# VectorE's share of the edge passes of a four-layer graph network, written out instead of looped

## The diff under test

A new helper runs a body as many times as there are steps, with plain integers for the step, the place in the ring and the round. VectorE's programs of the row projections, the four kinds of edge pass and the feed-forward block use it in place of the loop helpers. The operations, buffers and semaphores stay, and so do the programs of the other engines; tile numbers are still loaded at run time.

```diff
+def written_out(n, ring, body):
+
+    for j in range(n):
+        body(j, j % ring, j // ring)
...
@@ project_rows @@
-                in_rounds(dve, NT // B, 2, body)
+                written_out(NT // B, 2, body)
@@ score_pass @@
-                in_rounds(dve, NG, HOTS, body)
+                written_out(NG, HOTS, body)
@@ value_pass, relation_pass @@
-                in_rounds(dve, NG, RING, body)
+                written_out(NG, RING, body)
@@ gat_pass @@
-                in_steps(dve, NG, STEPS, LAG + 3, body)
+                written_out(NG + LAG + 3, STEPS, body)
```

## The computation

```python
x = _layernorm(x + _L0_gnn_ref(x, edge_index, edge_attr_32, ...))      # attention, 8 heads, and feed-forward
x = _layernorm(x + _L1_gnn_ref(x, edge_index))                         # 5 hops of A_hat @ h
x = _layernorm(x + _L2_gnn_ref(x, edge_index, W1, ..., W2, ...))       # two _gat_conv, 4 heads and 1
x = _layernorm(x + _L3_gnn_ref(x, edge_index, edge_type_8, ...))       # 8 relations

def _gat_conv(x, src, dst, W, a_src, a_dst, bias, heads, ch, concat):
    h = (x @ W).reshape(n, heads, ch)
    alpha_s = jnp.einsum('nhc,hc->nh', h, a_src)
    alpha_d = jnp.einsum('nhc,hc->nh', h, a_dst)
    e = jax.nn.leaky_relu(alpha_s[src] + alpha_d[dst], NEG_SLOPE)
    m = jax.ops.segment_max(e, dst, num_segments=n)
    ex = jnp.exp(e - m[dst])
    denom = jax.ops.segment_sum(ex, dst, num_segments=n)
    alpha = ex / (denom[dst] + EPS)
    out = jax.ops.segment_sum(h[src] * alpha[:, :, None], dst, num_segments=n)
    ...
```

## Baseline

| | |
|---|---|
| median of 3 runs | 9501.28 us (9490.69 to 9504.94) |
| profiled execution, its own time | 9504.73 us |
| its span | 9502.4 us |
| busy: PE, PEld | 6854.3, 5196.2 us |
| busy: DVE, ACT, POOL | 4824.0, 3132.2, 4348.2 us |
| DVE instructions counted | 17111 |
| instruction queue q14 | 344 packets, 2.82 MB |
| mean granted TensorE clock | 0.724 of full speed |

### One profiled run, no edit

How to read it: one execution, slowest core, us unless ns; L and a number is a source line. 1 busy time by engine, 2 the same in 40 slices (tenths; PEclk the granted TensorE clock), 3 DMA queues, 4 the chain that set the end, 5 groups by cost and what they waited for, 6 DMA issues and landing times. The chain is left out here.

```text
span 9502.4 us, 169445 instructions
## 1 busy us (share of the span) xinstructions
PE 6854.3 (72%) x40368; PEld 5196.2 (55%) x40369; DVE 4824.0 (51%) x17111; ACT 3132.2 (33%) x8262; POOL 4348.2 (46%) x4441
## 2 busy tenths in 40 slices
PE   5447676699651899999999946666557777577774
PEld 5136666577531565656565635555445555267774
DVE  5546666555555433333332255555655555644444
ACT  1024444477420000000000036666356666033332
POOL 1667777477664000000000046666367776067775
PEclk9656666699875999999999955555555555766666
DMA  3568888533100455555555422222232223212223
GB/s 104 92 171 257 257 259 255 119 79 78 45 0 14 160 184 178 184 181 184 177 183 180 172 43 48 47 47 46 32 58 50 50 50 46 110 51 51 51 51 48
DMA packets 584435, 1043.82 MB, mean 110 GB/s; under 512 B 168420, under 2 KB 413524, under 8 KB 549074
## 3 DMA queue, kind: packets, MB, share of 16 engines
q1 hardware_dynamic: 397602, 742.43, 24.1%
q0 software_dynamic: 155168, 284.37, 13.6%
q10 hardware_dynamic: 31248, 13.00, 0.8%
HBM read 851.64 MB, written 187.79 MB: 109 GB/s over the span
## 5 line engine op out<-in xcount | busy, mean ns | idle before, releaser
L1808 PE MATMUL ps_o<-hop_parts,hop_adj 128*128 128x384 bf16 x12985 | 2164.2, 327 | 238.3 <-DVEq L1843 238.3
L1808 PEld LDWEIGHTS ps_o<-hop_parts,hop_adj 128*128 128x128 bf16 x12985 | 1274.3, 98 | 1088.8 <-DVEq L1843 226.7
L1006 POOL TENSOR_TENSOR ln_l_rstd<-ln_l_var,minus_half 128x50 f32<-128x50 f32 x4 | 33.5, 8366 | 2617.3 <-DVE ln_l_var L991 2617.3
L2014 POOL DMA_INDIRECT g2p_got<-table_g,src_idx x832 | 812.3, 976 | 484.2 <-issue 214.5
L2014 POOL DMA_INDIRECT g1p_got<-table_g,src_idx x832 | 801.2, 963 | 465.1 <-issue 215.7
L1456 POOL DMA_INDIRECT r_got<-table_r,rel_idx x832 | 812.8, 977 | 437.1 <-issue 223.9
L1060 POOL DMA_INDIRECT a_got<-table_vq,src_idx x832 | 823.6, 990 | 409.6 <-issue 238.5
L730 POOL DMA_INDIRECT adj_dram<-t_val,t_idx x782 | 818.9, 1047 | 279.5 <-issue 250.2
L953 ACT COPY g1w_t<-ps_t 128x512 f32<-128x512 f32 x5 | 2.9, 585 | 2621.4 <-PE ps_t L937 2621.4
L2157 DVE TENSOR_TENSOR gat_sums<-gat_sums,ps_o 128x132 f32 (+1 forms) x1560 | 454.4, 291 | 628.5 <-issue 473.0
L1847 DVE TENSOR_REDUCE hop_total<-ps_o 128x128 f32<-128x384 f32 x265 | 147.8, 558 | 1216.2 <-PE ps_o L1818 1089.4
(11 more groups left out here) (509 smaller groups left out, 13975.0 us busy)
## 6 DMA issues: line engine op xcount, KB each, us to landing
hop_adj<-adj_dram SPq DMA_DIRECT2D x265, 1568.0 KB, 6.8
adj_dram<-zeros SPq DMA_DIRECT2D x53, 1568.0 KB
acc<-key_dram SPq DMA_DIRECT2D x208, 256.0 KB, 4.1
rows_dram<-a_got SPq DMA_DIRECT2D x208, 256.0 KB, 4.6
v_rows<-rows_dram SPq DMA_DIRECT2D x208, 256.0 KB
table_r<-rel_o SPq DMA_DIRECT2D x50, 512.0 KB, 2.6
a_got<-table_vq,src_idx POOLq DMA_INDIRECT x832
g1p_got<-table_g,src_idx POOLq DMA_INDIRECT x832
```

Source lines behind the costliest of these rows:

```text
L1808: last = pe.matmul(bank(at), adj[slot][:, s * P:(s + 1) * P], rows(hop, s), start=(s == 0), stop=(s == TILES - 1 and extra))
L2014: pool.indirect_dma_start(got[:, j % STEPS, u, :], None, table, bass.IndirectOffsetOnAxis(ap=m.src_idx[:, c:c + 1], axis=0)).then_inc(s_ga ...
```

## Measured

New time over old: 0.9839, so faster.

The kernel takes 9346.48 us (median of four runs, 9336.89 to 9354.88) against 9499.62 us for the kernel before in the same comparison: a ratio of 0.9839, 95% interval 0.9822 to 0.9856, or 153 us (1.6 per cent) less; the interval lies wholly below 1. The profiled execution took 9336.89 us, with a span of 9335.3 us, 167.1 us under the span before.

What follows compares the result with a forecast made beforehand. VectorE, with its waits, and GpSimd, issuing row gathers, were taken to alternate as the limit. Terms of 64 + 10 + 35 + 25 + 10 + 5, about 150 us off 9501.28, gave 9352 us, between 9270 and 9480.

Steps and rivals of the forecast that it cites:

- the path: VectorE's stall at the jump back: 5.86 us with nothing to wait for, while TensorE waits 4.72 us for VectorE.
- the score pass: Score pass, whose gathers and spills load the DMA engines heavily: 10 us less.
- the value pass: Value pass: 25 us less of 248.4 us lost before VectorE's additions; tile-number loads stay and GpSimd's scatter runs almost as long.
- the small terms, Feed-forward, projections and the relation pass: Feed-forward and projections: 5 us less together; relation pass, held by gathers: nothing.
- Jumps back: First graph-attention pass: the jump costs 4.3 us in each of 15 VectorE loop iterations, 64 us.
- The first graph-attention pass: First graph-attention pass: 64 us less from jumps, plus 10 us from plain rounds.
- 10 us for constants: Plain rounds of the first graph-attention pass: 10 us less as addresses and wait values become constants.
- The second graph-attention pass: Second graph-attention pass: 35 us less, with a stall nearer 4 us and gathers closer to the limit.
- the near limit: Second graph-attention pass: 832 gathers keep GpSimd busy for 812.3 us, before its gaps.
- The danger named: Score, value and two graph-attention passes: code fetches stall VectorE 0.8 us in 208 groups, 666 us; slower had chance 0.13.

## Review

### Why the prediction was right, and where only its sum was

The forecast was 9352 us, and 9346.48 us was measured. What held is the path: VectorE's time between its operations was on it, and removing that made the kernel faster. That the sum came within 6 us is luck. In the two profiled executions the score pass gave 82 us more than forecast, and the value pass, the two graph-attention passes and the small terms together 65 us less, so the errors largely cancelled.

**Main cause of the outcome: register work in the score pass.** With its loop, VectorE's sequencer computed addresses and wait values in registers in every step, and that work stood in line with its operations; one line's computations alone were 576 of 76 ns, 43.8 us, and all of VectorE's register and branch records in the pass 161.5 us. Written out, most are constants, and 57.4 us are left. The pass fell from 1216 to 1125 us. This is shown: with the score pass alone written out the kernel took 9409.31 us against 9499.53 us, 90 of the 153 us that the whole change gave, and with its code in a row but index and addresses still in registers the pass stayed at 1221 us. The forecast gave this pass 10 us, on the ground that its gathers and spills load the DMA engines. That is the term that failed: the load was taken for a limit, but the DMA engines' busy share of 0.83 rose to 0.89 at the same bytes once VectorE was faster. The idle time without a releaser before VectorE's operations in that pass, 292 us before and 139 us after, would have pointed there beforehand, though not to the size, since nearly half of it stayed.

**Jumps back, the mechanism that the forecast put first, made less than half of the gain.** With no jump back taken in the score pass and the two graph-attention passes, but all register work kept, the kernel took 9432.15 us against 9496.05 us for the kernel before beside it, 64 us less.

**The first graph-attention pass: right.** VectorE's stall of 5.86 us once in twelve groups was taken for the price of the jump, and 64 us plus 10 us for constants were forecast; the pass fell by 67.0 us, from 1239.8 to 1172.8. With the jumps taken out and the register work kept it fell by 59.1 us, and constants gave another 7.9 us. The forecast compared a round across the jump with a round of the tail that was already written out, a difference of 4.3 us. It counted 15 of these, one for each loop iteration; the loop jumps back 14 times, and 14 times 4.3 us is 60 us, close to the 59.1. The bare stall, 14 times 5.86 us = 82 us, would have been too much: the pass did not lose all of a stall.

**Constants paid only in the score pass.** From code in a row with its index still in a register to the full change, VectorE's register and branch records fell by 104.6 us in the score pass, by 61.3 us in the first graph-attention pass and by 46.6 us in the second; the passes became 96.2, 7.9 and 0.3 us shorter. So the same kind of work was on the path in one pass and nearly off it in the others. What holds the graph-attention passes instead was not tested.

**The second graph-attention pass: 14 us, not 35.** Its jumps are gone as well, and all of the 14 us come from them. Its 14 stalls of about 4 us, 56 us in the trace before, mostly turned into another wait: VectorE's wait for TensorE's turned scores over the pass rose from 73.9 us to 105.6 us with the jumps alone taken out, and to 129.7 us with the whole change. In the lists of waits (sum in us, count, longest), before, without jumps, and after:

```profile
DVE g2p_cut L2176 <- PE ps_o L2068: 73.9, 34, 2.5
```

```profile
DVE g2p_cut L2189 <- PE ps_o L2081: 105.6, 49, 2.9
```

```profile
DVE g2p_cut L2182 <- PE ps_o L2074: 129.7, 50, 3.1
```

What holds that exchange between VectorE, ScalarE and TensorE was not tested. The forecast named the gathers as the near limit, which the runs do not show.

**The value pass: +8 us, not -25.** VectorE reached its last addition 42 us sooner and then waited 65.8 us at the barrier instead of 16.0 us, because GpSimd's 540 scatters in the same block were still running. The forecast saw that they run almost as long but still booked a gain. With 60 scatters left out, the pass was 65 us shorter and the wait 0.3 us; with the loop put back in this pass alone the kernel took 9332 us, no longer than with the change.

**Feed-forward, projections and the relation pass** hardly moved: feed-forward by -0.9 us, the relation pass by +0.2 us, and all that lies outside the measured stages, projections included, by -1.2 us. For feed-forward and projections 5 us were forecast, for the relation pass nothing.

**The danger named did not come.** The forecast feared that code in a row, fetched all the time over the DMA engines, would make VectorE stand still in every group and cost 666 us. In the first graph-attention pass the instruction queue carried less, not more: 109 packets before and 67 after, in the views of DMA traffic over that pass:

```profile
q14 instruction: 109, 0.89, 0.2%
```

```profile
q14 instruction: 67, 0.55, 0.2%
```

With half of the jumps taken out it was 89 packets, with none left but registers kept 74. The Trainium skill, page "Runtime: NRT & Kernel Launch", section "Instruction fetch mechanics", says that code in a row is fetched ahead, and that a taken branch to a target outside the two instruction pages held makes the engine fetch it first. The traces agree as far as they go: in the graph-attention passes VectorE's sequencer is silent for 2.7 to 3.0 us behind every jump back, this silence goes with the jumps, and the loop fetches more. Which targets lay outside the pages held is in no trace. In the score pass, whose loop body is shorter (274 records of VectorE for an iteration, against 446 and 410 in the graph-attention passes), the silence behind a jump is 0.26 to 0.27 us and the jumps had no measurable price: with none of them taken the pass took 1220.7 us, against 1216.4. There the queue went from 17 packets to 55 when the pass was written out, and VectorE's longest idle time without a releaser is 1.5 us, against 1.2 us before.

### What to carry to other kernels

Look at what a loop costs in two parts: the stall once per jump back, read as a round across the jump minus a round of a written-out stretch, and the short idle times without a releaser before operations, which can be register work if the sequencer's rows show it. Where an engine is in line with the others, many stalls of 0.2 us can be worth more than a stall of 6 us that everybody notices: here 96 us in the score pass against 59 us in the first graph-attention pass. Where it is not in line, the same register work is worth next to nothing. And before booking a gain, find what else ends the same block: an engine that runs nearly as long takes the gain back at the barrier.

### What the runs showed of the hardware beyond that

- One register operation on VectorE's sequencer that computes an address took 57 to 86 ns here (57 ns before the additions of the value pass, 76 and 86 ns in the score pass), against 304, about 480 and 193 ns for the operations that they serve. VectorE stood idle for longer than that before such an operation: 39.4 us in 192 times, 0.2 us each, where the register operation took 86 ns.
- The price of a jump back is no constant. It was about 4.2 us of pass time in the first graph-attention pass (59.1 us for 14) and 1.0 us in the second (13.7 us for 14); with half of the jumps taken out of the first, the 7 that were left cost 12.4 us, 1.8 us each. The sequencer's records show one reason. Behind each jump of the first pass it was silent twice, for 2.7 to 2.8 us and, a table load later, for 1.8 to 2.4 us; behind the 7 that were left, and behind those of the second pass, there was only the first silence, of 2.7 to 3.0 us. What the second silence waits for is open.
